# Linear attention: the keys' bias added on TensorE in three bf16 parts, output projection one slot later, queries' stack prepared a slot sooner

**Profiler page.** How to read it: one execution, slowest core, us unless ns; L and a number is a source line. 1 busy time by engine, 2 the same in 40 slices (tenths; PEclk the granted TensorE clock), 3 DMA queues, 4 the chain that set the end, 5 groups by cost and what they waited for, 6 DMA issues and landing times.

```text
span 596.6 us, 16538 instructions
## 1 busy us (share of the span) xinstructions
PE 501.6 (84%) x5874; PEld 288.8 (48%) x5874; DVE 468.3 (78%) x1283; ACT 398.0 (67%) x949; POOL 349.5 (59%) x508
## 2 busy tenths in 40 slices
PE   3679888888887798998988987878887777999996
PEld 1345555655654443433433344555555544555553
DVE  4577778887756769799897986999989986677663
ACT  3325787778868667887977886766667633565561
POOL 6853556755655828888888787666677752001100
PEclk9965999999966899999999997999889978999999
DMA  7366312332001000000000022332333300001001
GB/s 207 82 146 167 70 49 73 90 92 58 24 1 40 1 1 1 2 0 2 1 2 1 0 66 67 78 77 73 88 88 88 70 2 1 19 18 35 18 18 36
DMA packets 30301, 29.07 MB, mean 49 GB/s; under 512 B 4312, under 2 KB 26768, under 8 KB 30240
## 3 DMA queue, kind: packets, MB, share of 16 engines
q1 hardware_dynamic: 28272, 25.84, 17.4%
q0 software_dynamic: 1104, 2.23, 1.6%
q10 hardware_dynamic: 864, 0.20, 0.2%
HBM read 9.11 MB, written 2.10 MB: 19 GB/s over the span
## 4 chain that ended last, share of the span: by engine, by line
PE 48%; DVE 19%; issue 12%; ACT 9%; POOL 8%; DMA 1%; SPq 1%; DVEq 0%; ACTq 0%; POOLq 0%
DVE X L1163 5%; PE PO L1509 4%; PE PB L1831 3%; PE PB L1832 2%; PE PA L1832 2%; PE PA L1831 2%; PE M L1357 2%; PE M L1521 2%; PE M L1367 2%; DVE rowmax L1013 2%; PE PA L1459 2%; DVE stats L919 2%; ACT xn L376 2%; PE M L1529 2%; PE M L1581 2%
## 5 line engine op out<-in xcount | busy, mean ns | idle before, releaser
L821 POOL TENSOR_SCALAR_AFFINE_SELECT Eq<-Eq 128x512 f32<-128x512 f32 x128 | 81.2, 660 | 64.1 <-ACT Eq L497 64.0
L497 ACT ACTIVATE Eq<-PB 128x512 f32<-128x512 f32 x128 | 69.5, 599 | 24.3 <-PE PB L1476 24.1
L746 POOL TENSOR_TENSOR rstd<-veps,halfneg 128x4 f32<-128x4 f32 x33 | 33.6, 1018 | 75.3 <-DVE veps L926 73.3
L1013 DVE TENSOR_REDUCE rowmax<-PA 128x4 f32<-128x512 f32 x86 | 57.0, 684 | 25.6 <-PE PA L1467 15.1
L566 ACT ACTIVATE Eq<-PO,G 128x128 f32<-128x128 f32 x256 | 69.7, 403 | 6.6 <-PE PO L1644 5.2
L858 POOL TENSOR_TENSOR Eq<-Eq 128x512 f32<-128x512 f32 x48 | 60.1, 1277 | 10.4 <-ACT Eq L566 10.0
L376 ACT ACTIVATE xn<-X,shift,rstd 128x128 f32<-128x128 f32 (+1 forms) x132 | 54.4, 491 | 9.7 <-POOL shift L748 9.6
L1509 PE MATMUL PO<-Eq,Vpad 128*32 128x128 f32 x1024 | 48.4, 306 | 13.1 <-ACT Oraw L482 10.0
L1163 DVE SCALAR_TENSOR_TENSOR X<-PA,G,X 128x128 f32<-128x128 f32 x160 | 43.1, 340 | 2.4 <-PE PA L1644 2.2
L1163 DVE SCALAR_TENSOR_TENSOR X<-PB,G,X 128x128 f32<-128x128 f32 x160 | 42.9, 338 | 0.8 <-PE PB L1644 0.5
L1509 PEld LDWEIGHTS PO<-Eq,Vpad 128*32 128x32 f32 x1024 | 25.5, 117 | 26.2 <-POOL Eq L821 5.9
(11 more groups left out here) (325 smaller groups left out, 1507.5 us busy)
## 6 DMA issues: line engine op xcount, KB each, us to landing
Kst<-KS SPq DMA_DIRECT2D x64, 128.0 KB, 2.7
Qst<-QS SPq DMA_DIRECT2D x64, 128.0 KB, 2.7
ctxg<-in_ctxT SPq DMA_DIRECT2D x17, 256.0 KB, 2.9
out_x<-X SPq DMA_DIRECT2D x8, 256.0 KB, 2.3
We<-in_We POOLq DMA_DIRECT2D x1, 1280.0 KB, 9.0
X<-in_x SPq DMA_DIRECT2D x2, 256.0 KB, 4.3
Qst<-mT SPq DMA_DIRECT2D x32, 8.0 KB
k<-in_k POOLq DMA_DIRECT2D x1, 256.0 KB, 4.3
```

The source lines that it names most:

```text
L497: nc.scalar.activation(Eq[c % NE][:, :, :].rearrange("s q t -> s (q t)"), PB[c % 2][:, :], ACT.Exp)\
L821: g_.affine_select(out=Eq[c % NE][:, :, :], in_=Eq[c % NE][:, :, :], compare_op=ALU.is_ge, fill=0.0, base=0, pattern=[[0, QUADS], [1, T]], ...
L1013: v.reduce_max(rowmax[:, b, i, :], PA[c % 3][:, :].rearrange("t (q s) -> t q s", q=QUADS), AX.X)\
```

**Starting point.**

| what | value |
|---|---|
| median of the timed runs | 594.35 us |
| the profiled execution's own time | 598.35 us |
| its span | 596.6 us |
| busy: TensorE (PE) | 501.6 us, 84% |
| busy: VectorE (DVE) | 468.3 us, 78% |
| busy: ScalarE (ACT) | 398.0 us, 67% |
| busy: GpSimd (POOL) | 349.5 us, 59% |

**Task.**

```python
x = x + tanh(g_ffn[0]) * mixture(layernorm(x))
# linear attention, 16 heads of 8 features
Q = (layernorm(x) @ Wq + bq).reshape(N, L, 16, 8)
K = (ctx @ Wk + bk).reshape(N, L, 16, 8)
V = (ctx @ Wv + bv).reshape(N, L, 16, 8)
Q, K = elu(Q) + 1, elu(K) + 1
# for every token t, over the tokens s <= t:
#   S = sum_s K[s] outer V[s],  Z = sum_s K[s]
#   out[t] = (Q[t] @ S) / (Q[t] * Z + 1e-6)
x = x + tanh(g_xattn[1]) * (out.reshape(N, L, 128) @ Wo + bo)
```

**Patch.** A 128-row bf16 matrix BK holds the keys' bias in rows 0, 32 and 64, as three bf16 parts that sum to it, and zeros elsewhere. A product of an all-ones matrix with BK, repeated over the four sequences, starts the keys' bank, and the projection of the keys is accumulated on it. VectorE's addition of the bias and its tile ksum are gone; min and relu read the bank itself. BK is made once, in the preparation. The output projection moves from slot 4 to slot 5; the queries' exponential on ScalarE from slot 2 to slot 1; phi of the queries on GpSimd ahead of the mask of slot 2; the XB addition from slot 3 to slot 1; the queries' low part on VectorE from slot 4 to slot 3.

```diff
@@ -151,13 +151,13 @@
         E4 = [Eq[k][:, :, :] for k in (2, 3, 4, 5, 0, 1)] + [Oraw[:, k, :].rearrange("s (i t) -> s i t", i=PLACES) for k in range(2)]
         phiQ = [sb(f"phiQ{u}", [128, W]) for u in range(2)]
         phiK = sb("phiK", [T, GB, D])
-        ksum = sb("ksum", [T, GB, D])
 
         Wq0 = sb("Wq0", [D, D]); Wk0 = sb("Wk0", [D, D]); Wv0 = sb("Wv0", [D, D]); Wo0 = sb("Wo0", [D, D])
         Wq1 = sb("Wq1", [D, D]); Wk1 = sb("Wk1", [D, D]); Wv1 = sb("Wv1", [D, D]); Wo1 = sb("Wo1", [D, D])
         cols = sb("cols", [128, 6])
         bvrep = sb("bvrep", [D, T])
         bo0 = sb("bo0", [T, D]); bo1 = sb("bo1", [T, D]); bk1 = sb("bk1", [T, D])
+        bkcut = sb("bkcut", [T, D], BF16); BK = sb("BK", [128, D], BF16); ONES = sb("ONES", [128, T], BF16)
         wg1 = sb("wg1", [D, HID]); bg1 = sb("bg1", [2 * HID, 1]); wg2 = sb("wg2", [2 * HID + 1, 2, E])
         We = sb("We", [D, E, D])
         BEd = sb("BEd", [128, W])
...
@@ -614,8 +614,7 @@
                 act.wait_ge(S["k3_min"], n + 1)
                 if not known(n, 1):
                     act.wait_ge(S["k3_phi"], n)
-                nc.scalar.activation(zmax["k"], ksum[:, :, :].rearrange("t b d -> t (b d)"), ACT.Relu)\
-                  .then_inc(S["k3_max"], 1)
+                nc.scalar.activation(zmax["k"], M1[:, :], ACT.Relu).then_inc(S["k3_max"], 1)
                 nc.scalar.activation(zexp["k"], zmin["k"], ACT.Exp).then_inc(S["k3_exp"], 1)
 
             def lin_place_keys(n, u, t):
@@ -671,9 +670,8 @@
                         linear_t(n, n + 1)
                     if p == 1:
                         lin_queries_max(n, u, t)
+                        lin_queries_exp(n, u, t)
                         lin_values_high(n, u, t)
-                    if p == 2:
-                        lin_queries_exp(n, u, t)
                     if p == 3:
                         lin_q_hi(n, u, t)
                     if p == 4:
@@ -882,12 +880,12 @@
 
             def linear_group(n, g, u, t):
                 for p in range(8):
+                    if p == 2 and n is not None:
+                        lin_phi_q(n, u, t)
                     if g is not None:
                         pool.wait_ge(S["p4_cp"], g * 8 + (p + 1))
                         mask_causal(E4[(2 * p + 1) % NE4]).then_inc(S["p4_aP"], 1)
-                    if p == 2 and n is not None:
-                        lin_phi_q(n, u, t)
-                    if p == 3 and not known(g, 1) and g is not None:
+                    if p == 1 and not known(g, 1) and g is not None:
                         xb_add(bo1, g - 1, "x3_ready", "p4_xb")
                     if p == 4 and n is not None:
                         lin_phi_k(n, u, t)
@@ -962,6 +960,16 @@
                 dve.wait_ge(S["w_rest"], W_REST)
                 v.tensor_scalar_mul(Wo1[:, :], Wo1[:, :], tg[:, 1:2])
                 v.tensor_scalar_mul(bo1[:, :], bo1[:, :], tg[:, 1:2]).then_inc(S["prep_rest"], 1)
+
+                v.memset(ONES[:, :], 1.0)
+                v.memset(BK[:, :], 0.0)
+                step(v.tensor_copy(bkcut[:, :], bk1[:, :]))
+                v.tensor_copy(BK[0:1, :], bkcut[0:1, :])
+                step(v.tensor_tensor(bk1[:, :], bk1[:, :], bkcut[:, :], ALU.subtract))
+                step(v.tensor_copy(bkcut[:, :], bk1[:, :]))
+                v.tensor_copy(BK[32:33, :], bkcut[32:33, :])
+                step(v.tensor_tensor(bk1[:, :], bk1[:, :], bkcut[:, :], ALU.subtract))
+                v.tensor_copy(BK[64:65, :], bk1[64:65, :]).then_inc(S["prep_rest"], 1)
 
 
                 v.tensor_scalar_mul(sg[:, 2:3], sg[:, 0:1], 2.0)
@@ -1191,7 +1199,6 @@
                     if g == GROUPS - 1 and k == 2:
                         lin_queries_low(0, 0, None)
                         lin_values_low(0, 0, None)
-                        lin_keys_biased(0, 0, None)
                         lin_keys_min(0, 0, None)
                     if g in (GROUPS - 5, GROUPS - 3) and k > 0:
                         last = v.memset(Vpad[(g - (GROUPS - 5)) // 2][:, k - 1, :, :], 0.0)
@@ -1239,19 +1246,11 @@
                 v.scalar_tensor_tensor(KS[u][:, 2, :], M0[:, :], cols[:, 4:5], KS[u][:, 0, :], ALU.add, ALU.subtract)\
                  .then_inc(S["v3_lo"], 1)
 
-            def lin_keys_biased(n, u, t):
+            def lin_keys_min(n, u, t):
                 dve.wait_ge(S["k3_ps"], n + 1)
                 if not known(n, 1):
-                    dve.wait_ge(S["k3_max"], n)
-                v.tensor_tensor(ksum[:, :, :], M1[:, :].rearrange("t (b d) -> t b d", b=GB),
-                                bk1[:, :].unsqueeze(1).broadcast_to([T, GB, D]), ALU.add).then_inc(S["k3_sum"], 1)
-
-            def lin_keys_min(n, u, t):
-                dve.wait_ge(S["k3_sum"], n + 1)
-                if not known(n, 1):
                     dve.wait_ge(S["k3_exp"], n)
-                v.tensor_scalar_min(zmin["k"], ksum[:, :, :].rearrange("t b d -> t (b d)"), 0.0)\
-                 .then_inc(S["k3_min"], 1)
+                v.tensor_scalar_min(zmin["k"], M1[:, :], 0.0).then_inc(S["k3_min"], 1)
 
             def lin_queries_low(n, u, t):
                 dve.wait_ge(S["q3_hi"], n + 1)
@@ -1285,12 +1284,10 @@
                     if p == 2 and n is not None:
                         lin_values_low(n, u, t)
                     if p == 3 and n is not None:
-                        lin_keys_biased(n, u, t)
                         lin_keys_min(n, u, t)
+                        lin_queries_low(n, u, t)
                     if before and p < 2:
                         invert(u, 2 * p, 2 * p + 2)
-                    if p == 4 and n is not None:
-                        lin_queries_low(n, u, t)
                     if before and p == 2:
                         normalise4(g - 1, u)
                     if p == 5 and n is not None:
@@ -1711,7 +1708,8 @@
                 if known(n, 1):
                     pe.wait_ge(S["gt_ready"], len(BATCHES))
                 else:
-                    pe.wait_ge(S["k3_sum"], n)
+                    pe.wait_ge(S["k3_min"], n)
+                    pe.wait_ge(S["k3_max"], n)
                 mm(M1[:, :], Wq1[:, :], xnT[:, :], start=True, stop=True).then_inc(S["q3_ps"], 1)
 
             def lin_values(n, u, t):
@@ -1723,7 +1721,12 @@
             def lin_keys(n, u, t):
                 pe.wait_ge(S["q3_max"], n + 1)
                 pe.wait_ge(S["q3_min"], n + 1)
-                project_by_token(u, Wk1, "k3_ps")
+                if known(n, 1):
+                    pe.wait_ge(S["prep_rest"], 2)
+                mm(M1[:, :], ONES[:, :], BK[:, :].unsqueeze(1).broadcast_to([128, GB, D]), start=True, stop=False)
+                for b in range(GB):
+                    last = mm(M1[:, cols_of(b)], ctxg[u][:, cols_of(b)], Wk1[:, :], start=False, stop=b == GB - 1)
+                last.then_inc(S["k3_ps"], 1)
 
             def lin_key_sums(n, u, t):
 
@@ -1779,7 +1782,7 @@
                         lin_values(n, u, t)
                     if p == 2 and n is not None:
                         lin_keys(n, u, t)
-                    if p == 4 and not known(g, 1):
+                    if p == 5 and not known(g, 1):
                         linear_out(g - 1, GROUPS if n is None else n + 1)
                     if p == 6 and n is not None:
                         lin_key_sums(n, u, t)
@@ -1793,7 +1796,8 @@
 
             def linear_out(g, keys_read):
                 pe.wait_ge(S["p4_o"], g + 1)
-                pe.wait_ge(S["k3_sum"], keys_read)
+                pe.wait_ge(S["k3_min"], keys_read)
+                pe.wait_ge(S["k3_max"], keys_read)
                 if known(g, 1):
                     pe.wait_ge(S["prep_rest"], 1)
                 for b in range(GB):
```

**Predicted.** VectorE was taken as the limit in the linear attention and the preparation. 594.35 - 4.5 won in the groups + 2.2 for the preparation = 592.05, with TensorE's vanished wait perhaps a little less: 591.8 us, range 589.0 to 595.0.

**Outcome.** The kernel now needs 1.0% less time.

The kernel after takes 588.56 us, the median of eight runs (583.87 to 590.19); the kernel before, timed beside it, 593.41 us (eight runs). The ratio is 0.9896 with a 95% interval of 0.9873 to 0.9919: faster by 1.04%, about 6.2 us; the two medians differ by 4.85 us. The prediction had 591.8 us, a gain of 2.55 us, with a range from 589.0 to 595.0.

A forecast was written before the change was run, and what follows sets the result against it.

The forecast's parts named there:

- VectorE sets the pace: Linear attention, steady stretches: VectorE is the limiting engine, busy 15.68 and 15.64 us of 16, TensorE 13.38 and 11.68.
- 0.5 to 0.65 us a group: Linear attention: net gain in each of seven steady groups, 0.5 us for the first, about 4.5 us won.
- at about the same price: Linear attention, keys: minimum and ReLU reading PSUM instead of SBUF cost VectorE and ScalarE about what they did.
- paid in full, 2.2 us: Preparation at 198 us: nine small VectorE instructions cutting the bias add 2.2 us once, VectorE being the busy engine there too.
- should be met: Output projection, one slot later: ScalarE's ReLU should be done, where it had waited 1.05 us of TensorE time for the addition.
- The way to the other side: Linear attention: TensorE waits about 0.7 us longer per group than VectorE saves, time about 598 us; chance of slower 0.11.

**Why the gain was twice what was predicted.**

**The main cause.** In the linear attention VectorE's work set the time of a group (a step) at full clock: 16.18 us of a step of 16.54. The change took 1.43 us of it away, not the 0.68 us of the bias addition: busy time fell to 14.75 us and the step to 15.15 us. About half of that is the addition, and half are VectorE instructions that got shorter because they no longer ran beside a long GpSimd instruction. Over the seven steps of the two traces this makes 7.3 us (116.53 to 109.21 us, with two steps at a reduced clock behind the first in before and one in after; the first has 0.79 in both) where 4.5 us were predicted. The second error points the same way: the preparation was charged with 2.2 us, and by the traces about 0.4 us came through. The timed gain is 6.2 us by the ratio and 4.85 us by the medians, against 2.55 us predicted.

**"VectorE sets the pace": right at full clock, with one exception.** Four kernels bear it out, each at full clock. Work and step were 16.18 and 16.54 us before, 15.37 and 15.80 with all the moves and the bias still on VectorE, 15.24 and 15.64 with all of the change but the XB addition moved, 14.75 and 15.15 with all of it. In these steps VectorE's only listed wait is 0.21 us. Moving the output projection alone took away TensorE's wait of 1.05 us and changed nothing in the step (16.52 us, VectorE 16.16), so that wait was idle time that cost nothing. The exception is one step of before at full clock: VectorE worked 15.61 us, and the step took 16.76.

```profile
460.50 0.40 PE L1376 MATMUL PB<-Qst,Kst 32*128 32x128 f16 x8 [1.41 <-DVE Oraw L1276]
461.01 0.69 DVE L1276 TENSOR_TENSOR Eq<-PB,triT 128x512 f32<-128x512 f32 x1 [0.65 <-PE PB L1376]
```

VectorE waited 0.65 us for the first scores made from the next group's stack of queries, which TensorE started 5.3 us after that stack's transfer was issued (455.16 us). So in before less work for VectorE was not by itself a shorter step; the stack had to come sooner too. It did: its transfer is issued 2.4 us after the keys' minimum starts in before and 1.6 us in after.

**"0.5 to 0.65 us a group": the step that failed.** The prediction priced the moves at nothing on VectorE, even at 0.1 to 0.3 us against it, and took 0.68 us for the addition as the whole gain. That small price came out (the values' low part starts 0.17 us later); what was missing is the gain. The moves alone, with the addition still on VectorE, made the kernel 0.77% faster (0.9923, interval 0.9898 to 0.9948), more than the 0.43% forecast for the whole change. What was overlooked stood in the trace of before. The queries' low part (the second f16 part of the queries, which VectorE computes from two tiles in SBUF) took 1.16 us while GpSimd's XB addition ran; the addition of four columns in the statistics, also with two inputs in SBUF, took 0.67 us beside GpSimd's masking. In after they take 0.68 and 0.15 us. For the low part the cause is shown by one edit: with the XB addition alone put back beside it, it took 1.39 us and VectorE's work per step went from 14.75 to 15.24 us. It ended about 0.54 us after GpSimd's instruction each time: 1.47 us of XB from 402.19 us ends at 403.66, the low part at 404.20. The Trainium skill's page "SBUF — State Buffer", section "Who interferes with whom", says that a VectorE instruction with two SBUF inputs contends with a GpSimd instruction that reads SBUF, and that the order of issue decides which of the two is blocked. The trace agrees with the first, with the durations just given; the second the records can't decide, for the statistics' addition is recorded 0.02 us ahead of the mask where it took 0.67 us, and 0.01 us ahead where it took 0.15 us.

The part of the statistics' addition, 0.52 us, is luck: nothing in the change aims at it. It took 0.15 us in four of seven groups of before too, and 0.16 us in the kernel with the bias on TensorE and nothing moved; what decides, by these rows, is how VectorE and GpSimd happen to meet, and no run isolates it.

**Minimum and ReLU from PSUM "at about the same price": right against before, not free.** The minimum took 0.68 us reading the bank and 0.68 us reading ksum before, where a GpSimd mask was running when it began, but 0.43 us reading ksum with the moves alone, where the mask began only with it. So putting the bias on TensorE gave up a possible 0.25 us: from the moves alone to the full change the step fell by 0.65 us (15.80 to 15.15), made of 0.68 us for the addition and 0.45 us for the low part, less 0.25 us for the minimum and 0.23 us of small differences, most of it on the instruction ahead of the statistics' addition.

**The preparation "paid in full, 2.2 us": wrong twice, in opposite ways.** The nine instructions take 4.2 us, a first cast alone 1.11 us. But in that stretch VectorE isn't the limit: soon behind it, it waited 4.12 us for TensorE before and 2.12 us after. From the scaling that stands ahead of the added work to the end of that wait there are 12.58 us before, 12.97 us after, and again 12.58 us with the cutting of the bias left out, so 0.39 us came through. From the same scaling to the linear attention there are 147.4 us before, 147.9 us after and 147.7 us with the cutting left out, at most 0.5 us more; the timing of the kernel without the cutting (0.9854, interval 0.9825 to 0.9883, against 0.9896) can't tell this from more. The product that adds the bias took 0.39 us where 0.3 us was estimated, in TensorE's idle time as predicted.

**The output projection's new condition "should be met" in slot 5: nearly, and the place matters more than the prediction says.** In slot 5 TensorE waits 0.35 us for ScalarE's ReLU. With the bias on TensorE and no move at all it waited 2.67 us; VectorE then waited 1.26 us for the scores behind the projection, and the step was 17.1 us at full clock with VectorE working only 15.3 us of it, longer than before's 16.54. The two shortest of its six executions took 596.26 and 599.04 us against 595.01 us. With the projection alone back in slot 4 and all else as after, TensorE waited 1.53 us and VectorE 1.16 us, and the kernel took 1.0052 of before (1.0031 to 1.0072) in place of 0.9896; how much of that is the wait, and how much the reduced clock of its five last steps, isn't shown. The prediction counted the move as a small extra; no kernel with the bias on TensorE and the projection in slot 4 was faster than before.

**The way to the other side** that the prediction named, TensorE waiting because the low part and the values' high part stand ahead of evictions, didn't come: VectorE's work still sets the step. But there is a second limit close by. Holding only the transfer of the queries' stack for 0.9 us, with every engine's work as in after, made a full-clock step 16.45 us instead of 15.49 with VectorE's work unchanged, and the kernel 600.64 us, about 12 us more than after; most of its steps ran at a reduced clock, whose share in the 12 us isn't known.

**What stays open.** A step at 0.90 of TensorE's clock takes 17.0 to 17.3 us in before and in after alike, TensorE being busy 14.9 us in it; so in these traces the gain is in steps at full clock, and how many a kernel gets differs: of the last five steps one was at a reduced clock in after, two in before, all five in the run with the projection back in slot 4, none in the one with the bias alone. What the engine did before a fall doesn't differ in a way that these traces explain. Each kernel has one trace, so how much of a timed difference is such steps is not known either.

**What to carry to other kernels.**

Before pricing a change on the busiest engine, compare the durations of one instruction form across its occurrences: where the same form takes 0.67 and 0.15 us, or 1.16 and 0.68 us, look what GpSimd runs beside it, for moving that can be worth as much as removing an instruction. Work that is handed from one engine to another changes who frees a buffer; move the next writer of that buffer behind the new, later reader in the same edit. An engine's idle wait is worth nothing until it is shown to end something: a wait of 1.05 us vanished without moving the step, while one of 2.67 us in the same place held the step at 17.1 us although VectorE's work had fallen. Work added to an engine that waits soon behind it costs only what the wait doesn't take: 0.4 of 4.2 us here.

**What was not expected of the hardware.**

- A VectorE addition over 128x4 took 0.15 us in most groups and 0.67 us beside a GpSimd mask over 128x508 (0.63 us): the small instruction is lengthened by nearly the whole of the large one.
- It goes both ways: beside VectorE's low part (0.68 us) a GpSimd product over 128x4 took 0.76 us, and 0.20 us otherwise.
- The same minimum over 128x512 took 0.43 us from SBUF undisturbed, 0.68 us from PSUM, and up to 1.27 us in the first group from SBUF, beside a GpSimd product that had begun before it. The Trainium skill's page "VectorE: DVE Perf Modes", section "Why PSUM operands drop a tier", says that an fp32 PSUM operand keeps VectorE at its basic rate; 0.43 against 0.68 us agrees.
- A copy of one partition of 128 bf16 elements took 0.52 and 0.64 us in the preparation, while GpSimd masked beside it, and the subtraction over all 128 partitions behind it 0.27 and 0.67 us.
- At a granted clock of 0.90 the steps of before and after take the same 17.0 to 17.3 us. Over all the kernels measured here steps at 0.82 take 18.5 to 19.1 us, and from the third step on those at full clock range from 15.05 to 17.1 us.
